# The second stage of a two-layer kernel: from eight interleaved chains per engine to single pieces with ages of their own

**Profile.** The page is one execution under the profiler, slowest core; times in us unless marked ns, Lnnn a source line. Parts: engine busy times, 40 slices in busy tenths (PEclk is TensorE's granted clock), DMA queues, the critical chain, the costliest instruction groups (busy, mean ns, idle before and its releaser), DMA issues. The chain is left out here.

```text
span 1384.2 us, 34736 instructions
## 1 busy us (share of the span) xinstructions
PE 1204.3 (87%) x13103; PEld 1095.5 (79%) x13103; DVE 937.6 (68%) x2658; ACT 690.0 (50%) x2096; POOL 739.5 (53%) x1006
## 2 busy tenths in 40 slices
PE   4889999999956888798888885399999999999995
PEld 3678888888735777687777774399999999999995
DVE  4477777777635788778788764456676666767663
ACT  1356776776632555455455442245454454555551
POOL 1355545555424445566566654544756656575652
PEclk9899999999956999999999996599999999999998
DMA  7410000000030010011011010123443433434222
GB/s 182 79 33 4 3 3 3 4 3 3 4 94 2 20 24 22 18 25 24 16 24 24 16 24 20 54 67 77 81 104 77 82 76 81 103 53 106 47 47 23
DMA packets 77620, 60.69 MB, mean 44 GB/s; under 512 B 37355, under 2 KB 71695, under 8 KB 77455
## 3 DMA queue, kind: packets, MB, share of 16 engines
q1 hardware_dynamic: 55118, 36.93, 10.3%
q0 software_dynamic: 19968, 21.14, 9.4%
q10 hardware_dynamic: 2368, 0.40, 0.2%
HBM read 38.44 MB, written 19.99 MB: 42 GB/s over the span
## 5 line engine op out<-in xcount | busy, mean ns | idle before, releaser
L2157 ACT ACTIVATE d_hid<-banks,expert_b 128x246 f32<-128x246 f32 x320 | 131.7, 463 | 205.0 <-PE banks L2188 200.6
L2026 POOL DMA_INDIRECT out<-x_stream,d_who x80 | 130.1, 1627 | 147.9 <-DVE x_stream L2114 122.9
L2086 DVE TENSOR_TENSOR d_hid_lower<-d_hid,d_hid_upper 128x492 fp32r<-128x492 f32 x160 | 102.7, 670 | 127.4 <-ACT d_hid_upper L2149 127.4
L2188 PE MATMUL banks<-d_xg_upper,d_w_upper 128*128 128x246 f32 x640 | 180.9, 283 | 8.7 <-DVE d_xg_lower L2077 5.2
L2206 PE MATMUL banks<-d_w_upper,d_hid_upper 128*123 128x256 f32 x640 | 182.5, 285 | 0.0
L2188 PE MATMUL banks<-d_xg_lower,d_w_upper 128*128 128x246 f32 x640 | 180.5, 282 | 0.0
L2188 PE MATMUL banks<-d_xg_upper,d_w_lower 128*128 128x246 f32 x640 | 180.2, 282 | 0.0
L2206 PE MATMUL banks<-d_w_lower,d_hid_upper 128*123 128x256 f32 x640 | 179.6, 281 | 0.0
L2206 PE MATMUL banks<-d_w_upper,d_hid_lower 128*123 128x256 f32 x640 | 179.6, 281 | 0.0
L609 POOL TENSOR_TENSOR a_xf<-a_xf,a_hT 128x256 f32<-128x256 f32 x128 | 87.8, 708 | 86.8 <-DVE a_xf L688 86.8
L2188 PEld LDWEIGHTS banks<-d_xg_upper,d_w_upper 128*128 128x128 f32 x640 | 123.1, 192 | 10.5 <-issue 6.7
(11 more groups left out here) (293 smaller groups left out, 3287.2 us busy)
## 6 DMA issues: line engine op xcount, KB each, us to landing
expert_w<-in_L_ffn_W SPq DMA_DIRECT2D x16, 1024.0 KB, 5.4
x_stream<-in_L_attn_query SPq DMA_DIRECT2D x64, 64.0 KB, 2.2
out<-b_x SPq DMA_DIRECT2D x64, 64.0 KB, 4.4
normed<-y_stream SPq DMA_DIRECT2D x64, 64.0 KB
y_stream<-in_L_wmod SPq DMA_DIRECT2D x1, 1536.0 KB, 10.0
d_who<-lists,get POOLq DMA_INDIRECT x80, 2.8
x_stream<-normed,d_who POOLq DMA_INDIRECT x80, 2.8
out<-x_stream,d_who POOLq DMA_INDIRECT x80, 3.8
```

The costliest lines, as they stand in the source:

```text
L2026: pool.indirect_dma_start(out=out[:, :], out_offset=bass.IndirectOffsetOnAxis(ap=token_of(m, n, i), axis=0), in_=res[n % 2][:, i, :], in_o ...
L2086: dve.tensor_tensor(hs[slot % 2][1][:, fs, :], hid[:, fs, :], hs[slot % 2][0][:, fs, :], ALU.subtract).then_inc(HD[f"lower{j}"], 1)
L2157: act.activation(hid[:, f, :], m.bank[1 + j][:, (f % 2) * GROUP:(f % 2 + 1) * GROUP], ACT.Gelu_apprx_tanh, bias=m.b1[s][:, f:f + 1]).then_ ...
L2188: last = pe.matmul(m.bank[1 + f // 2][:, (f % 2) * GROUP:(f % 2 + 1) * GROUP], w1[w][:, k, f * P:(f + 1) * P], xg[slot % 2][x][:, k * GROU ...
```

**Old kernel.**

- median of 3 runs: 1384.7 us (1382.93 to 1385.44)
- profiled execution, its own time: 1386.0 us
- its span: 1384.2 us
- busy PE / VectorE / ScalarE / GpSimd, whole span: 87% / 68% / 50% / 53%
- add of the logits (L1573), one per tile, first and last start: 471.1 us and 859.5 us
- PE busy, granted clock in 452 to 550 us: 86.49 of 98.00 us, 1.00
- VectorE busy in 452 to 550 us: 77.26 of 98.00 us

**Computes.**

```python
yn = ((y - mean) * rsqrt(var + LN_EPS)); x = x + ga * (yn * ln_w + ln_b) @ W_o      # "heads"
h = layernorm(x) * (1 + cb) + sb;        x = x + gb * (h @ (W + lilora).T + b)      # "ffn"
h = layernorm(x) * (1 + ca) + sa                                                    # "value"
v = h @ Wkv[d:].T + bkv[d:]
def step(W, inp):                        # scanned over time
    xt, vt = inp
    y = xt @ W.T
    gW = scale * ((y - vt).T @ xt)
    return (W - eta * gW, y)             # "gram", "inverse", "train"
x = x + ga * ys
h = layernorm(x) * (1 + cb) + sb
logits = h @ Wg + bg                     # "route"; top-2 of 8, places counted  # "pick", "settle"
```

**Change tried.** Every generator is cut into functions of one piece of work (`t1_of`, `x1_of`, `power1_of`, ...). Each engine gets a list of (piece, age): in round i the pieces are issued in the order of the list, each on tile i minus its age. So two pieces of one chain may lie a round apart (`gram_of` has age 2 on TensorE, `p_of` age 3 on VectorE), and pieces of different chains are mixed freely. The arithmetic instructions and the buffers stay the same. Semaphores are grouped anew, waits that the old order implied are written out, and the two extra semaphore increments per norm and logits piece on VectorE fall away. `send`, the scatter of the tokens' list entries, has age 7 instead of 6, `pick` 6 instead of 5.

```diff
-        CHAINS = dict(heads=0, ffn=1, value=2, gram=2, masked=2, inverse=3, train=4, route=5, pick=5, settle=6, send=6)
...
 # GpSimd
-            unrolled_pipeline(in_order(heads, ffn, value, route, send), TILES, S)
+            in_turn([(x2b_of, 5), (rstd1_of, 3), (vh_of, 1), (rh_of, 1), (ve2_of, 6), (rstd2_of, 6), (send, 7),
+                     (xb_of, 0), (x1b_of, 1), (ve0_of, 1), (ve1_of, 2), (rstd0_of, 1)], TILES)
...
 # VectorE
-                dve.bn_stats(stats[i][:, :], x).then_inc(steps["stats"], 1)
-                dve.wait_ge(*steps("stats", t))
-                dve.sem_inc(passed["dve"], 1)
-                dve.bn_aggr(mv[i][:, :], stats[i][:, :]).then_inc(steps["mv"], 1)
...
+            def aggr0_of(t):
+                if t:
+                    dve.wait_ge(*PL("ve0", t - 1))
+                dve.wait_ge(*D("st0", t))
+                dve.bn_aggr(mv[0][:, :], stats[0][:, :]).then_inc(D["ag0"], 1)
...
-            unrolled_pipeline(in_order(heads, ffn, value, masked, train, route, pick, settle), TILES, S)
+            in_turn([(x1_of, 1), (stats0_of, 1), (aggr0_of, 1), (stats1_of, 2), (aggr1_of, 2), (t3_of, 5), (p_of, 3),
+                     (logits_of, 6), (inverse_of, 3), (x3_of, 5), (pick, 6), (diff_of, 4), (s2_of, 0), (xhat_of, 1),
+                     (xm1_of, 2), (h_of, 2), (stats2_of, 5), (aggr2_of, 5), (yn_of, 0), (settle, 6), (xm2_of, 5),
+                     (h4_of, 5), (t2_of, 1), (x2_of, 1), (t1_of, 0)], TILES)
...
 # ScalarE
-            unrolled_pipeline(in_order(heads, ffn, value, inverse, train, route, settle), TILES, S)
+            in_turn([(power2_of, 4), (es_of, 5), (h2T_of, 2), (inverse2_of, 4), (power3_of, 4), (ynT_of, 1),
+                     (inverse3_of, 4), (h3T_of, 3), (power4_of, 4), (power5_of, 4), (h4T_of, 6), (w_of, 5),
+                     (inverse4_of, 4), (power1_of, 3), (inverse5_of, 4), (sq_of, 0), (settle, 6),
+                     (inverse1_of, 3)], TILES)
...
 # TensorE
+            def update1_of(t):
+                if t:
+                    pe.wait_ge(*A("i5", t - 1))
+                pe.wait_ge(*D("t0", t))
+                pe.wait_ge(*A("pw1", t))
+                pe.matmul(upbank[:, 0:P], m.ident[:, :], inv[t % S][:, :], start=True, stop=False, skip_group_check=True)
+                pe.matmul(upbank[:, 0:P], pw[1][:, 0, :], inv[t % S][:, :], start=False, stop=False,
+                          skip_group_check=True).then_inc(TE["up1"], 1)
...
-            unrolled_pipeline(in_order(heads, ffn, value, gram, inverse, train, route, settle), TILES, S)
+            in_turn([(settle, 6), (update1_of, 3), (square2_of, 3), (err_of, 4), (square3_of, 3), (h2T_of, 1),
+                     (y_of, 4), (h3T_of, 2), (update2_of, 3), (f_of, 1), (ynT_of, 0), (square4_of, 3),
+                     (update3_of, 3), (z_of, 0), (h4T_of, 5), (square5_of, 3), (update4_of, 3), (dw_of, 4),
+                     (gram_of, 2), (logits_of, 5), (update5_of, 3), (square1_of, 2), (xw_of, 3)], TILES)
```

More of the change, by code:

```diff
@@ L1313, in ffn_and_training @@
         x3_out = [sem(f"b_x3_out{s}") for s in range(S)]
[L1315 to L1337, removed]
+        D = Signals(sem, "b_dve", a="s2 yn t1 x1 st0 ag0", b="xhat t2 x2 st1 ag1", c="xm1 h p t0", d="diff t3 x3",
+                    e="st2 ag2 xm2 h4 lgd")
+        PL = Signals(sem, "b_pool", a="xb vh rh", b="x1b ve0 rs0", c="ve1 rs1", d="x2b", e="ve2 rs2")
+        A = Signals(sem, "b_act", a="sq ynTa", b="h2Ta", c="h3Ta pw1 i1 pw2 i2 pw3 i3", d="pw4 pw5 i4 i5 es",
+                    e="w h4Ta")
+        TE = Signals(sem, "b_pe", a="ynT z h2T f", b="h3T g sq1 up1 sq2 sq3", c="up2 sq4 up3 sq5 up4 up5 xw err y",
+                    d="dw h4T", e="lg")
         KD = Steps(sem("pick_dve"), "best0 eq0 rank0 first0 oh0 rest best1 eq1 rank1 first1 oh1 gap den gate0 gate1 "
@@ L1429, in send, with xb_of @@
                         send_tile(u)
-            def heads(t, slot, turn):
-                yield 2
+            def xb_of(t):
                 if t:
[L1434 to L1440, removed]
@@ L1464, in route @@
[L1464 to L1469, removed]
-            unrolled_pipeline(in_order(heads, ffn, value, route, send), TILES, S)
+                    pool.wait_ge(*D("x1", t - 1))
@@ new lines, in xb_of, with vh_of, rh_of @@
+                pool.tensor_tensor(xb[:, :], at(m.x, t), m.wob[:, :], ALU.add).then_inc(PL["xb"], 1)
+            def vh_of(t):
+                pool.wait_ge(*D("s2", t))
+                pool.tensor_tensor(vh[:, :], s2[:, :], m.head_eps[:, :], ALU.add).then_inc(PL["vh"], 1)
+            def rh_of(t):
+                if t:
+                    pool.wait_ge(*D("yn", t - 1))
+                pool.wait_ge(*PL("vh", t))
+                pool.tensor_tensor(rh[:, :], vh[:, :], m.half[:, :], ALU.pow).then_inc(PL["rh"], 1)
@@ new lines, in x1b_of, with x2b_of, ve0_of @@
+            def x1b_of(t):
+                pool.wait_ge(*D("x1", t))
+                pool.tensor_tensor(x1b[:, :], x1[t % S][:, :], m.bf[:, :], ALU.add).then_inc(PL["x1b"], 1)
+            def x2b_of(t):
+                pool.wait_ge(*D("xm1", t))
+                pool.tensor_tensor(x2[t % S][:, :], x2[t % S][:, :], m.bvg[:, :], ALU.add).then_inc(PL["x2b"], 1)
+            def ve0_of(t):
+                pool.wait_ge(*D("ag0", t))
+                pool.tensor_tensor(ve[0][:, :], mv[0][:, 1:2], m.eps[:, :], ALU.add).then_inc(PL["ve0"], 1)
@@ new lines, in rstd0_of, with ve1_of, rstd1_of @@
+            def rstd0_of(t):
+                if t:
+                    pool.wait_ge(*D("xhat", t - 1))
+                pool.wait_ge(*PL("ve0", t))
+                pool.tensor_tensor(rstd[0][:, :], ve[0][:, :], m.half[:, 0:1], ALU.pow).then_inc(PL["rs0"], 1)
+            def ve1_of(t):
+                pool.wait_ge(*D("ag1", t))
+                pool.tensor_tensor(ve[1][:, :], mv[1][:, 1:2], m.eps[:, :], ALU.add).then_inc(PL["ve1"], 1)
+            def rstd1_of(t):
+                if t:
+                    pool.wait_ge(*D("h", t - 1))
+                pool.wait_ge(*PL("ve1", t))
+                pool.tensor_tensor(rstd[1][:, :], ve[1][:, :], m.half[:, 0:1], ALU.pow).then_inc(PL["rs1"], 1)
@@ new lines, in ve2_of, with rstd2_of @@
+            def ve2_of(t):
+                pool.wait_ge(*D("ag2", t))
+                pool.tensor_tensor(ve[2][:, :], mv[2][:, 1:2], m.eps[:, :], ALU.add).then_inc(PL["ve2"], 1)
+            def rstd2_of(t):
+                if t:
+                    pool.wait_ge(*D("h4", t - 1))
+                pool.wait_ge(*PL("ve2", t))
+                pool.tensor_tensor(rstd[2][:, :], ve[2][:, :], m.half[:, 0:1], ALU.pow).then_inc(PL["rs2"], 1)
+            in_turn([(x2b_of, 5), (rstd1_of, 3), (vh_of, 1), (rh_of, 1), (ve2_of, 6), (rstd2_of, 6), (send, 7),
+                     (xb_of, 0), (x1b_of, 1), (ve0_of, 1), (ve1_of, 2), (rstd0_of, 1)], TILES)
@@ new lines, in yn_of, with t1_of @@
+            def yn_of(t):
+                if t:
+                    dve.wait_ge(*TE("ynT", t - 1))
+                dve.wait_ge(*PL("rh", t))
+                dve.scalar_tensor_tensor(heads_of(yn[:, :]), spread(rh[:, :], HEAD), HEAD ** 0.5, heads_of(at(m.y, t)),
+                                         ALU.mult, ALU.mult).then_inc(D["yn"], 1)
+            def t1_of(t):
+                if t:
+                    dve.wait_ge(*D("x1", t - 1))
+                dve.wait_ge(*TE("z", t))
+                dve.tensor_tensor(t1[:, :], hbank[:, CH:2 * CH], m.mod[0][:, 2, :], ALU.mult).then_inc(D["t1"], 1)
@@ new lines, in stats1_of, with aggr1_of, xm1_of @@
+            def stats1_of(t):
+                dve.wait_ge(*D("x2", t))
+                dve.bn_stats(stats[1][:, :], x2[t % S][:, :]).then_inc(D["st1"], 1)
+            def aggr1_of(t):
+                if t:
+                    dve.wait_ge(*PL("ve1", t - 1))
+                dve.wait_ge(*D("st1", t))
+                dve.bn_aggr(mv[1][:, :], stats[1][:, :]).then_inc(D["ag1"], 1)
+            def xm1_of(t):
+                dve.wait_ge(*D("ag1", t))
+                dve.scalar_tensor_tensor(xm[1][:, :], x2[t % S][:, :], mv[1][:, 0:1], m.mod[1][:, 1, :],
+                                         ALU.subtract, ALU.mult).then_inc(D["xm1"], 1)
@@ new lines, in stats2_of, with aggr2_of, xm2_of @@
+            def stats2_of(t):
+                dve.wait_ge(*D("x3", t))
+                dve.bn_stats(stats[2][:, :], x3[t % S][:, :]).then_inc(D["st2"], 1)
+            def aggr2_of(t):
+                if t:
+                    dve.wait_ge(*PL("ve2", t - 1))
+                dve.wait_ge(*D("st2", t))
+                dve.bn_aggr(mv[2][:, :], stats[2][:, :]).then_inc(D["ag2"], 1)
+            def xm2_of(t):
+                dve.wait_ge(*D("ag2", t))
+                dve.scalar_tensor_tensor(xm[2][:, :], x3[t % S][:, :], mv[2][:, 0:1], m.mod[1][:, 4, :],
+                                         ALU.subtract, ALU.mult).then_inc(D["xm2"], 1)
@@ new lines, in xhat_of, with t2_of @@
+            def xhat_of(t):
+                if t:
```

(232 more changed lines are left out.)

221 lines of the change are left out of this document (50 added, 171 removed).

**Predicted.** No engine was taken as full; fixed orders hold up the second stage's rounds, with VectorE's floor at 10.5 us and 10.9 us expected. 1384.7 - 35 (rounds) - 3.5 (picks) + 5 (filling, draining) = 1351 us, range 1334 to 1374 us.

**After the run.** Faster: a run takes 1.6% less time than it did.

| | before | after |
|---|---|---|
| median (4 runs each) | 1385.07 us (1382.93 to 1386.97) | 1362.99 us (1361.86 to 1364.07) |
| ratio, 95% interval | | 0.9841 (0.9824 to 0.9858) |
| profiled execution, its span | 1386.0, 1384.2 us | 1364.1, 1362.3 us |
| ordinary round (start to start of `t1`) | 12.0 us | 11.38 us |

What follows compares the result with a forecast made beforehand.

Steps and rivals of the forecast that it cites:

- a tight loop between PE and VectorE: Second stage: mask, first squaring, `xw`, PE's pieces up to `z`, then `t1` as VectorE's last piece; expected to be tight.
- a floor of 10.5 us: Second stage, ordinary round: VectorE's 9.68 us busy plus 0.8 us of small gaps that stay.
- its 1.5 us of waits: VectorE's waits per ordinary round: GpSimd power 0.71, gram matrix 0.29, projection 0.27, heads' power 0.23 us; 1.50 in all.
- GpSimd's powers: Second stage: in the new lists followed with old durations, they come in time; before, VectorE waited 0.71 us for one.
- the 10.9 us per round: Second stage: expected ordinary round after the change, from 12.0 us; 1.1 us less in each of 32 rounds, 35 us.
- ScalarE's lateness: Second stage, ordinary round: ScalarE's long `h2T` delays `f` by some 0.2 us.
- 0.5 us for each of seven picks: Rounds with a pick: `settle` still waits for VectorE's pick, so only 3.5 us in all beyond the ordinary gain.
- 5 us back for filling and draining: Pipeline's filling and draining: about as many rounds, single pieces bound by latency; 5 us taken off the gain.
- the other side: Tight loop doesn't close, ScalarE delivers a power or `ynT` late: rounds of 12.5 us, 1401 us; chance of slower 0.08.

**Why the direction was right, and 12 us were missing.**

**The main cause.** Once the pipeline is full, a round lasts as long as one loop of waits: PE works down its list to the projection `z`; VectorE takes the result up with `t1` and goes through its own list to the next piece that PE waits for. Before the change that return was `xhat` (the normalised `x`, which PE transposes), 3.75 us after `t1`; after it, the mask `p`, 3.02 us after `t1`. PE's leg went from 8.25 to 8.36 us. That is 12.0 us against 11.38 us per round, 13.9 us in 24 such rounds. With one more addition of 128x256 elements put into VectorE's leg the round grew by 0.42 us and the kernel took 1375.1 us, 12 us more; with the same addition put where VectorE waits for `z`, 1363.0 us, no more at all. With the old order and ages in the new form (its pieces and waits) it took 1380.44 us: of the 22 us, 17.4 are the order's, and 4.7 the form's. In the ordinary round alone they share more evenly: the form took 0.28 us off it and the order 0.34 us. By the traces, 12.1 of the 20.3 us that the order gave lie in the rounds with a pick and in draining; the start and the filling took 5.3 us back.

**Right: the kind of loop that would bind.** The prediction named a tight loop between PE and VectorE, of the mask, the first squaring, `xw` (a projection), PE's pieces up to `z`, and `t1`. It is the loop that the trace shows, and the run with the addition inside it confirms it.

**Wrong: the yardstick.** The sum went from VectorE's 9.68 us of work and 0.8 us of gaps to a floor of 10.5 us, as if its 1.5 us of waits were what could be had. After the change VectorE is busy for only 8.48 us per round and waits more, 2.3 us in four places, and the round is 11.38 us all the same. The same instructions take it 1.2 us less, but nearly all of that lies outside its leg of the loop, where the added instruction cost nothing either. Nor did GpSimd's powers all come in time, as the prediction had it: VectorE still waits 0.44 us for one, outside the loop.

**Wrong in size: the waits in PE's leg.** The step that missed is the 10.9 us per round, in which ScalarE's lateness was counted with 0.2 us, for the projection `f`. PE stands 0.18 us for an update of the inverse, 0.44 us ahead of the third squaring and 0.26 us ahead of `f`: 0.88 us. VectorE's leg itself held one more removable piece: with `t3` and the mask ahead of the second statistics and aggregate, the leg fell from 3.02 to 2.55 us and a round from 11.38 to 10.90 us. With a transpose put ahead of the third squaring on top of that, the waits of 0.44 and 0.26 us went, and a round fell from 10.90 to 10.43 us, the kernel from 1352.99 to 1337.78 us. So the forecast's 10.9 us could be had, but not by the order as it was given. At 0.62 instead of 1.1 us per round, 32 rounds give 20 us instead of 35.

**Wrong the other way, and so offsetting: the rounds with a pick, filling and draining.** The prediction counted 0.5 us for each of seven picks beyond the ordinary gain and gave 5 us back for filling and draining, a net loss of 1.5 us. Beyond the ordinary 20 us there is a gain of 2.1 us in its place; this error of 3.6 us in the other direction hid a part of the 15 us that the rounds lacked. The three picks in full rounds gave 6.8 us, of which 1.9 are the ordinary gain: 5.0 us, and not 1.5. Draining became shorter, by 4.0 us, and filling and the start together longer, by 3.0 us.

PE waited 2.4 us for the pick instead of 3.54 us:

```profile
559.30 0.33 PE L2020 MATMUL banks<-c_oh,c_ahead 128*128 128x128 f32 x1 [2.39 <-DVE c_oh L1635]
```

Before, the first squaring and `xw` came behind that wait; after, PE does them ahead of it. Here are the three rounds from `t1` to `t1`, before, then after:

```profile
554.06:572.32 18.26, 13.41 (x79) 11.87 (x78) 13.06 (x42) 6.54 (x21) 7.92 (x13) 0.91 0.08 18
656.23:674.25 18.02, 13.41 (x79) 11.86 (x78) 13.09 (x42) 6.54 (x21) 7.97 (x13) 0.91 0.08 19
758.23:777.46 19.23, 14.23 (x79) 12.69 (x78) 13.09 (x43) 6.54 (x21) 8.80 (x14) 0.82 0.09 18
```

```profile
552.31:567.31 15.00, 12.21 (x79) 10.32 (x79) 12.13 (x43) 6.57 (x21) 8.16 (x13) 1.00 0.09 22
647.26:664.88 17.62, 14.94 (x80) 13.17 (x79) 11.94 (x42) 6.57 (x21) 7.90 (x13) 0.81 0.08 17
744.53:760.58 16.05, 13.37 (x80) 11.66 (x79) 12.14 (x42) 6.57 (x21) 9.31 (x15) 0.89 0.08 18
```

The columns are those of the windows view: stretch, length, busy PE, weight loads, VectorE, ScalarE, GpSimd, and the granted clock of PE, 1.00 being its upper level of 2.4 GHz. A lower value means that a part of the stretch ran at the lower level (1.2 GHz). The three rounds after the change wait equally long for the pick (2.39, 2.40 and 2.40 us) and differ by their clock: 15.00 us at 1.00, 16.05 us at 0.89, 17.62 us at 0.81. Compared at nearly the same clock, a pick round became shorter by 1.6 us (19.23 to 17.62 us, at 0.82 and 0.81) and by some 2.1 us (18.26 and 18.02 to 16.05 us, at 0.91 and 0.89). An estimate from the rows, 0.62 us of ordinary gain and 1.15 us less wait, gives 1.8 us for each, 5.3 of the 6.8 us; that leaves 1.5 us, for the clock as far as these rows show. Filling points the same way: its third interval took 12.09 us after the change, at 0.82, and 14.40 us at 0.64 in the trace with the addition where VectorE is idle. What decides the clock of such a stretch, no run here isolates.

**Did not happen: the other side.** The prediction's rival was a round of 12.5 us, from a loop that ScalarE makes late with a power or `ynT` (the transposed output of the heads). ScalarE does make it late, by 0.88 us, of which a power has 0.44, but the round of 11.38 us stayed below the old one.

**What to carry to other kernels.**

When several engines run fixed lists round after round, look for the one loop of waits whose legs add up to the round, and count only what lies on it. Idle time of an engine elsewhere, and work taken off it elsewhere, are worth nothing, as the same addition at two places shows (12.1 us and 0). When one piece is moved out of such a loop, look at what slides to its end instead: with the mask alone moved earlier the round stayed at 11.39 us, with `t3` (which frees the bank that PE writes next) moved too it fell to 10.90 us. And count the short waits for evictions inside the engine that looks busiest: two of them, 0.7 us per round, gave 0.47 us per round when one transpose was moved, and most of a gain of 15 us.

**What the runs showed of the hardware.**

VectorE's instructions with two SBUF inputs take either some 0.45 us or twice that, with the same shape, by what GpSimd does beside them. From the view of line groups, 500 to 800 us, before and then after:

```profile
L1494 DVE SCALAR_TENSOR_TENSOR b_yn<-b_rh,y_stream 128x256 f32<-128x256 f32 x24 | 22.7, 946 | 5.5 <-POOL b_rh L1440 5.4
L1568 DVE SCALAR_TENSOR_TENSOR y_stream<-b_xm,b_rstd,mod 128x256 f32<-128x256 f32 x24 | 22.6, 940 | 17.1 <-POOL b_rstd L1469 17.1
```

```profile
L1602 DVE SCALAR_TENSOR_TENSOR y_stream<-b_xm,b_rstd,mod 128x256 f32<-128x256 f32 x25 | 12.2, 487 | 9.6 <-POOL b_rstd L1459 9.2
L1488 DVE SCALAR_TENSOR_TENSOR b_yn<-b_rh,y_stream 128x256 f32<-128x256 f32 x24 | 10.2, 426 | 0.4 <-POOL b_rh L1421 0.4
```

Before, each of them ran beside a GpSimd addition of 128x256 elements; after, neither does, and another one, `x3`, took over the place beside such an addition in most rounds (833 ns in the mean), here with 0.95 us instead of 0.42:

```profile
581.91 0.73 POOL L1429 TENSOR_TENSOR b_x<-b_x,bvg 128x256 f32<-128x256 f32 x1
581.96 0.95 DVE L1597 TENSOR_TENSOR b_x<-b_t,b_x 128x256 f32<-128x256 f32 x1
```

This fits what the Trainium skill states in "SBUF — State Buffer", Who interferes with whom: a VectorE instruction with two SBUF inputs contends with a GpSimd instruction that reads SBUF, and the one that comes second is blocked. The small ones cost nothing that can be seen here: at 584.92 the kernel after makes `h`, also with two SBUF inputs, in 0.48 us beside GpSimd's power over 128x4 elements, which lasts 1.07 us. No run here takes the GpSimd instruction away by itself.
